# Softmax bias taken as negated row maxima, and every weight remainder computed on VectorE, in a two-layer block on eight cores

## What was changed

The score scale is applied when ScalarE copies q out of PSUM, no longer in the exponential. The row maxima are written negated straight into the bias tile, so the product that made the bias is gone, with its semaphore. The remainders that GpSimd made are put into VectorE's program: one ahead of the loop, the others in the loop, each after the maxima of its turn, in the turns in which ScalarE makes the hi part (`split_at` is `{0: wo 0, 1: wq 2, 2: wo 1, 5: wq 3, 7: wo 2, 11: wo 3}`, weight group by turn).

```diff
--- before.py
+++ after.py
@@ -466,16 +466,16 @@
         self.q = sb("q", [P, self.QS, T])
         self.probs = sb("probs", [P, 2, 6 * P])
         self.pt_a, self.pt_b = sb("pt_a", [P, 2, 2, 2 * P]), sb("pt_b", [P, 2, 2, P])
-        self.mx, self.nb, self.rs, self.ri = (sb(s, [P, 2, 4]) for s in ("mx", "nb", "rs", "ri"))
+        self.nb, self.rs, self.ri = (sb(s, [P, 2, 4]) for s in ("nb", "rs", "ri"))
         self.o_hi, self.o_lo = sb("o_hi", [P, self.OS, T], F32R), sb("o_lo", [P, self.OS, T], F32R)
         self.ps_s = banks[:, 0:4].rearrange("p (u h) n -> p u h n", u=2)
         self.ps_q, self.ps_t = banks[:, 4, 0:T], banks[:, 5]
 
         self.ps_tb, self.ps_o = banks[:, 6, 0:T], banks[:, 6, T:2 * T]
         self.ps_h = banks[:, 7].rearrange("p (t n) -> p t n", t=TT)
-        (self.q_made, self.q_taken, self.s_made, self.maxed, self.nb_made, self.exp_made, self.inverted, self.p_made,
+        (self.q_made, self.q_taken, self.s_made, self.nb_made, self.exp_made, self.inverted, self.p_made,
          self.ta_made, self.tb_made, self.pta_copied, self.ptb_copied, self.o_made, self.o_his, self.o_los, self.wo_made) = (
-            sem(s) for s in ("q_made", "q_taken", "s_made", "maxed", "nb_made", "exp_made", "inverted", "p_made",
+            sem(s) for s in ("q_made", "q_taken", "s_made", "nb_made", "exp_made", "inverted", "p_made",
                              "ta_made", "tb_made", "pta_copied", "ptb_copied", "o_made", "o_his", "o_los", "wo_made"))
 
         self.parts = [(h, slice(0, 2 * P), slice(2 * h * P, 2 * (h + 1) * P)) for h in range(2)]
@@ -546,7 +546,7 @@
         act.wait_ge(self.q_made, u + 1)
 
         wait_after(act, self.s_made, u - self.QS + 1)
-        self.nc.scalar.activation(self.q[:, u % self.QS], self.ps_q, ACT.Copy).then_inc(self.q_taken, 1)
+        self.nc.scalar.activation(self.q[:, u % self.QS], self.ps_q, ACT.Copy, scale=self.SCALE).then_inc(self.q_taken, 1)
 
     def exps(self, act, u):
         act.wait_ge(self.nb_made, u + 1)
@@ -554,7 +554,7 @@
         wait_after(act, self.tb_made, u - 1)
         for n, (h, src, dst) in enumerate(self.parts):
             op = self.nc.scalar.activation(self.probs[:, u % 2, dst], self.ps_s[:, u % 2, h, src], ACT.Exp, bias=self.nb[:, u % 2, n:n + 1],
-                                           scale=self.SCALE, accum_out=self.rs[:, u % 2, n:n + 1])
+                                           accum_out=self.rs[:, u % 2, n:n + 1])
         op.then_inc(self.exp_made, 1)
 
     def take_pt_a(self, act, u):
@@ -574,10 +574,8 @@
         dve.wait_ge(self.s_made, u + 1)
 
         wait_after(dve, self.exp_made, u - 1)
-        nc.vector.reduce_max(self.mx[:, u % 2, 0:2], ps[:, :, 0:T], axis=X)
-        nc.vector.reduce_max(self.mx[:, u % 2, 2:4], ps[:, :, T:T + P], axis=X).then_inc(self.maxed, 1)
-        dve.wait_ge(self.maxed, u + 1)
-        nc.vector.tensor_scalar(self.nb[:, u % 2], self.mx[:, u % 2], -self.SCALE, None, ALU.mult).then_inc(self.nb_made, 1)
+        nc.vector.reduce_max(self.nb[:, u % 2, 0:2], ps[:, :, 0:T], axis=X, negate=True)
+        nc.vector.reduce_max(self.nb[:, u % 2, 2:4], ps[:, :, T:T + P], axis=X, negate=True).then_inc(self.nb_made, 1)
 
     def normalize(self, dve, u):
         nc = self.nc
@@ -646,11 +644,10 @@
         IN0_AT = (7, 8)
 
         DT_AT, B_AT = Attention.NU - 5, Attention.NU - 4
-        ON_DVE = 3
         ld = [sem(f"ld{i}") for i in range(RAW)]
-        (ld_x, ld_small, ld_in0, w_his, w_los, w_los_pool, in0_his, in0_los, constants, xn_made, hn_made, x_turned, hn_turned, xn_his, hn_his, xn_los, hn_los,
+        (ld_x, ld_small, ld_in0, w_his, w_los, in0_his, in0_los, constants, xn_made, hn_made, x_turned, hn_turned, xn_his, hn_his, xn_los, hn_los,
          k_made, k_took, v_made, v_took, h_made, t_made, t_turned, t_taken, t_his, t_los, added, spread, w_halved) = (sem(s) for s in (
-            "ld_x", "ld_small", "ld_in0", "w_his", "w_los", "w_los_pool", "in0_his", "in0_los", "constants", "xn_made", "hn_made", "x_turned", "hn_turned",
+            "ld_x", "ld_small", "ld_in0", "w_his", "w_los", "in0_his", "in0_los", "constants", "xn_made", "hn_made", "x_turned", "hn_turned",
             "xn_his", "hn_his", "xn_los", "hn_los", "k_made", "k_took", "v_made", "v_took", "h_made", "t_made", "t_turned", "t_taken",
             "t_his", "t_los", "added", "spread", "w_halved"))
 
@@ -674,15 +671,12 @@
 
         def w_lo_done(eng, n):
 
-            if n < ON_DVE:
-                eng.wait_ge(w_los, n + 1)
-            else:
-                eng.wait_ge(w_los_pool, n - ON_DVE + 1)
-
-        def split_rest(engine, eng, n, done):
+            eng.wait_ge(w_los, n + 1)
+
+        def split_rest(dve, n):
             hi, lo = weights[n][1]
-            eng.wait_ge(w_his, n + 1)
-            engine.tensor_tensor(lo, raw[:, n % RAW], hi.bitcast(F32), ALU.subtract).then_inc(done, 1)
+            dve.wait_ge(w_his, n + 1)
+            nc.vector.tensor_tensor(lo, raw[:, n % RAW], hi.bitcast(F32), ALU.subtract).then_inc(w_los, 1)
 
         def turn_rows(pe, bank, src):
 
@@ -716,12 +710,6 @@
         @block.gpsimd
         def _(pool):
             mixer.pool_setup(pool)
-            for n in range(ON_DVE, NW - 1):
-                split_rest(nc.gpsimd, pool, n, w_los_pool)
-            for c in range(KH):
-                pool.wait_ge(in0_his, c + 1)
-                nc.gpsimd.tensor_tensor(in0[1][:, c], in_raw[:, c], in0[0][:, c].bitcast(F32), ALU.subtract).then_inc(in0_los, 1)
-            split_rest(nc.gpsimd, pool, NW - 1, w_los_pool)
             mixer.pool_starts(pool)
 
         @block.tensor
@@ -925,16 +913,16 @@
             for t in range(TT):
                 op = nc.vector.tensor_scalar(hn[:, t], xn[:, t], rstd2[:, t:t + 1], None, ALU.mult)
             op.then_inc(hn_made, 1)
-            split_rest(nc.vector, dve, 0, w_los)
+            split_rest(dve, 0)
             dve.wait_ge(hn_his, 1)
             for c in range(KH):
                 op = nc.vector.scalar_tensor_tensor(out=hn_lo[:, c], in0=by_half(banks[:, 1])[:, c], scalar=k["ln1_w"][:, c:c + 1],
                                                     in1=hn_hi[:, c].bitcast(F32), op0=ALU.mult, op1=ALU.subtract)
             op.then_inc(hn_los, 1)
-            split_rest(nc.vector, dve, 1, w_los)
+            split_rest(dve, 1)
             dve.wait_ge(xn_his, 1)
             nc.vector.tensor_tensor(xn_lo, by_half(banks[:, 0]), xn_hi.bitcast(F32), ALU.subtract).then_inc(xn_los, 1)
-            split_rest(nc.vector, dve, 2, w_los)
+            split_rest(dve, 2)
             nc.vector.tensor_copy(ident_bf[:], ident)
             nc.vector.tensor_copy(mask_bf[:, 0:T], k["mask"])
             nc.vector.tensor_copy(mask_bf[:, T:], k["mask"][:, P:]).then_inc(constants, 1)
@@ -943,6 +931,7 @@
             a.maxima(dve, 0)
             a.normalize(dve, 0)
             a.maxima(dve, 1)
+            split_rest(dve, 3)
             for u in range(a.NU):
                 if u > 0:
                     a.split_o(dve, u - 1)
@@ -951,6 +940,12 @@
                     a.normalize(dve, u + 1)
                 if u + 2 < a.NU:
                     a.maxima(dve, u + 2)
+                if u in split_at:
+                    split_rest(dve, split_at[u])
+                if u in IN0_AT:
+                    c = IN0_AT.index(u)
+                    dve.wait_ge(in0_his, c + 1)
+                    nc.vector.tensor_tensor(in0[1][:, c], in_raw[:, c], in0[0][:, c].bitcast(F32), ALU.subtract).then_inc(in0_los, 1)
                 if u == 3:
                     mixer.dve_negate(dve)
                 if u == B_AT:
```

## What the kernel has to compute

```python
q = (h @ wq).reshape(b, s, NH, D).transpose(0, 2, 1, 3)
k = (h @ wk).reshape(b, s, NKV, D).transpose(0, 2, 1, 3)
v = (h @ wv).reshape(b, s, NKV, D).transpose(0, 2, 1, 3)
...
scores = jnp.einsum('bhqd,bhkd->bhqk', q, k) / jnp.sqrt(jnp.float32(D))
causal = jnp.tril(jnp.ones((s, s), bool))
scores = jnp.where(causal, scores, jnp.finfo(scores.dtype).min)
attn = jax.nn.softmax(scores, axis=-1)
out = jnp.einsum('bhqk,bhkd->bhqd', attn, v)
out = out.transpose(0, 2, 1, 3).reshape(b, s, NH * D)
return out @ wo
```

## The kernel as it stood

| | us |
|---|---|
| time, median of 3 runs (lowest to highest) | 327.36 (326.99 to 328.14) |
| the profiled execution: its time; span of its slowest core | 326.89; 325.1 |
| spans of the eight cores | 320.1 to 325.1 |
| PE busy over the span | 274.6 (84%) |
| VectorE busy over the span | 163.9 (50%) |
| ScalarE busy over the span | 141.4 (43%) |
| GpSimd busy over the span | 25.4 (8%) |
| line 580, the 16 bias products, busy in sum | 10.7 |
| line 589, the 64 normalising products, busy in sum | 18.6 |
| line 723, GpSimd's two remainders of the mixer's input weight (1160 columns each), busy in sum | 5.4 |

### Profiler output for the unedited kernel

One profiled execution on the slowest core, in us unless ns is written; L12 is line 12 of the kernel. 1 busy time (PEld: TensorE's weight loads), 2 busy tenths in 40 slices (PEclk: granted clock), 3 DMA queues, 4 the chain that ended last, 5 costly groups with the idle time before them and its releaser, 6 DMA issues. The chain is left out here.

```text
span 325.1 us, 5169 instructions; the slowest of 8 cores (320.1 to 325.1 us)
## 1 busy us (share of the span) xinstructions
PE 274.6 (84%) x1898; PEld 225.5 (69%) x1898; DVE 163.9 (50%) x412; ACT 141.4 (43%) x360; POOL 25.4 (8%) x23
## 2 busy tenths in 40 slices
PE   0697889979778767899999999999960997999993
PEld 0685677657657664799999897999940674656682
DVE  2746778787665789013351164123324288880231
ACT  1757866866753765222223222022120677522230
POOL 0005222180200000000000000000002000000000
PEclk9999999999997967699999999999995599999999
DMA  7889800000096000156688788672772739200000
GB/s 155 291 220 319 305 21 0 2 0 3 8 293 226 0 3 0 65 175 222 207 274 284 262 253 247 225 255 94 276 277 84 323 69 316 90 0 2 3 0 16
DMA packets 13652, 47.64 MB, mean 147 GB/s; under 512 B 1320, under 2 KB 6712, under 8 KB 12344
## 3 DMA queue, kind: packets, MB, share of 16 engines
q1 hardware_dynamic: 13192, 45.99, 43.0%
q10 hardware_dynamic: 432, 1.28, 1.5%
HBM read 47.10 MB, written 0.17 MB: 145 GB/s over the span
## 5 line engine op out<-in xcount | busy, mean ns | idle before, releaser
L1074 PE MATMUL banks<-t_kv,t_raw 128*128 128x128 f32 x512 | 64.8, 281 | 1.6 <-PEq L2138 1.6
L1074 PEld LDWEIGHTS banks<-t_kv,t_raw 128*128 128x128 f32 x512 | 62.4, 196 | 4.8 <-issue 3.8
L1131 DVE TENSOR_TENSOR t_x_g<-t_x_r,banks 128x256 f32<-128x256 f32 x32 | 13.5, 422 | 68.7 <-ACT t_x_r L1119 68.6
L1119 ACT ACTIVATE t_x_r<-banks 128x256 f32<-128x256 f32 x32 | 12.3, 384 | 72.7 <-PE banks L1074 72.7
L1086 PE MATMUL banks<-t_raw,t_x_g 128*128 128x256 f32 x128 | 33.0, 381 | 0.1
L556 ACT ACTIVATE t_probs<-banks,t_nb 128x256 f32<-128x256 f32 (+1 forms) x64 | 26.0, 423 | 6.6 <-DVE t_nb L580 6.5
L1086 PEld LDWEIGHTS banks<-t_raw,t_x_g 128*128 128x128 f32 x128 | 21.9, 191 | 2.1 <-DVE t_x_g L1131 0.5
L685 POOL TENSOR_TENSOR t_early<-t_raw,t_early 128x1024 fp32r<-128x1024 f32 x7 | 16.7, 2382 | 62.8 <-ACT t_early L827 62.8
L589 DVE TENSOR_SCALAR t_probs<-t_probs,t_ri 128x256 f32<-128x256 f32 (+1 forms) x64 | 18.6, 355 | 0.6
L595 DVE COPY t_pt_b<-banks 128x256 f32<-128x256 f32 x16 | 6.8, 425 | 15.3 <-PE banks L531 15.3
L1835 DVE SCALAR_TENSOR_TENSOR t_x_g<-t_x_r,t_w_router,banks 128x176 f32<-128x176 f32 x16 | 5.6, 392 | 16.3 <-ACT t_x_r L1823 16.3
(11 more groups left out here) (334 smaller groups left out, 595.5 us busy)
## 6 DMA issues: line engine op xcount, KB each, us to landing
t_raw<-in_x_w SPq DMA_DIRECT2D x32, 768.0 KB, 5.1
t_raw<-in_x_w SPq DMA_DIRECT2D x4, 1088.0 KB, 5.7
t_x_raw<-in_x_w SPq DMA_DIRECT2D x4, 1088.0 KB, 10.8
t_raw<-in_wq_tiles SPq DMA_DIRECT2D x4, 512.0 KB, 10.6
t_raw<-in_wo_tiles SPq DMA_DIRECT2D x4, 512.0 KB, 6.7
t_in_raw<-in_in_w SPq DMA_DIRECT2D x1, 1344.0 KB, 14.6
t_in_raw<-in_in_w SPq DMA_DIRECT2D x1, 1160.0 KB, 10.9
t_s_delta<-in_delta SPq DMA_DIRECT2D x1, 1024.0 KB, 6.8
```

What stands on the lines that cost most here:

```text
L1074: mm = self.nc.tensor.matmul(self.ps_uv[s % 2][:, (i * JS0 + j) * CAP:(i * JS0 + j + 1) * CAP], raw[:, first:first + P], self.buf["x"][:, ...
L1119: self.nc.scalar.activation(self.buf["r"][:, s % 2], self.ps_uv[s % 2][:, 0:JS0 * CAP], ACT.Relu).then_inc(self.relued, 1)
L1131: self.nc.vector.tensor_tensor(self.buf["g"][:, s % 2], self.buf["r"][:, s % 2], self.ps_uv[s % 2][:, JS0 * CAP:], ALU.mult).then_inc(self ...
```

## Measured

The edit saved 1.6% of the run time.

The kernel with the change takes 322.22 us (median), against 327.42 us for the kernel before: a ratio of 0.9838, with a 95% interval of 0.9817 to 0.9859, so 1.6% faster, or 5.3 us by that ratio. Some executions of any kernel here run with a die at a lower clock; they are left out of every ratio.

A forecast was written before the change was run, and what follows sets the result against it. The prediction took TensorE to bound the attention loop, losing time only where VectorE is late; about 2.5 us of waits on probabilities and 1.7 on lo parts, 4.2 us together, would go, giving 323.2 us, range 320.6 to 326.2.

The forecast's parts named there:

- That VectorE was held, not busy: Attention loop: VectorE is held while GpSimd works; the bias product takes 170 ns at the median but up to 1591 ns.
- That the holding is the bias product's: Attention loop: the 16 bias products taken out sum to 10.7 us, of which 2.7 us is work and 8.0 us holding.
- That VectorE's load hardly changes: VectorE in the loop: loses 10.7 us of bias products, gains 11.4 us of remainders; the order changes, the load hardly.
- The sum: TensorE's waits on VectorE in the attention loop: 4.2 us go, from those on probabilities and lo parts.
- those on the probabilities: TensorE's waits on probabilities in the attention loop: of 4.3 us about 2.5 go.
- those on the lo part of the head outputs: TensorE's waits on lo parts in the attention loop: of 6.7 us about 1.7 go.
- those on the copied part: TensorE's waits on copies in the attention loop: 1.2 us, of which nothing goes.
- The rival of a slower kernel, 331 us,: Attention loop: holds were hidden; nine remainders delay the head output's lo part, 7.5 us against 16 x 0.23 saved; slower 0.06.
- That the stages behind keep the gain: Stages behind the attention loop: they start 4.2 us sooner, are bound by TensorE and so keep it.

## Looking back

### Why the prediction came out right, and where its sum was off

**Main cause.** The attention loop was slow because VectorE's products from SBUF to SBUF, and its subtractions of two SBUF tiles, wait until an instruction of GpSimd that is already running has ended. Before, GpSimd made nine weight remainders of 2.4 to 2.7 us inside the loop; in six turns the small bias product, 0.17 us of work, took 1.5 to 1.6 us, with the exponentials behind it, and in another turn four normalising products took 3.10 us instead of 1.01. The change took the product out and GpSimd's work away, and the loop (first to last transpose) fell from 77.1 to 72.1 us, which is 5.0 of the 5.3 us that the kernel gained. Three measurements show the cause, and not only that it fits: with GpSimd's remainders merely cut into two instructions each, ready no sooner, the longest bias product fell from 1591 to 395 ns and the kernel to 0.9924 of its time; with only those three of the nine remainders on VectorE that met one of its products, beside the bias change, the whole gain was there (0.9835, against 0.9838); and with throwaway subtractions on GpSimd added to the changed kernel, which nobody waits for, the loop went from 72.1 to 83 to 85 us, a part of it through TensorE's granted clock, which stood at 0.50 for 10.2 to 13.7 us of that loop. The gain is not that VectorE has one instruction less in a turn: with the remainders moved to VectorE and the bias product kept, the loop had 3.6 of the 5.0 us. Nor is it that the remainders are ready sooner: cut in two on GpSimd they were not, yet the kernel was faster, and with six of nine left there at 2.4 us the whole gain was there.

The Trainium skill's page "SBUF — State Buffer", section "Who interferes with whom", says that VectorE and GpSimd share one pair of SBUF ports as an exclusive lock held for a whole instruction, that scalar products between SBUF tiles and subtractions of two SBUF tiles can want it, and that reductions never do. The traces agree: products of 0.17 us became 1.59, remainders of 1.36 became 2.60, and reductions inside a remainder, which read PSUM here, kept their 0.68 and 0.41 us.

**That VectorE was held, not busy: right.** The prediction read it from one product that ended together with GpSimd's remainder, and from the distance of the median (170 ns) to the maximum (1591 ns).

**That the holding is the bias product's: too narrow.** The prediction counted 8.0 us of holding, all of it in the 16 products that are taken out. In the kernel before the normalising products were held too: the turn in which four of them took 3.10 us is 1.35 us shorter after the change (6.73 to 5.38), and just as short with the bias product kept. And with the bias half of the change alone and GpSimd's remainders left where they were, the kernel was no faster (0.9989, interval 0.9954 to 1.0023). The first eight turns gained 4.2 us, and then the faster loop ran its normalising products into the mixer weight's two remainders, 5.28 us back to back: four products of 1.01 us in sum took 4.57, TensorE idled 3.70 us, and its granted clock stood at 0.50, the 1.2 GHz level, for some 5 us after, so that one turn took 9.9 us, against 5.9 before. A hold belongs to the pair of instructions, not to the one that happens to meet it. The forecast did not suffer, as the change also takes GpSimd's work away, whatever it would have held.

**That VectorE's load hardly changes: right.** 11.3 us of remainders came to VectorE and 10.7 us of products left; with the remainders on VectorE and the bias product kept the loop still fell to 73.4 or 73.5 us on six of eight cores.

**The sum: 4.2 us predicted, 5.0 us of loop measured.** By TensorE's waits over the loop, those on the probabilities were to fall by 2.5 us and fell by 2.1 (4.3 to 2.2); those on the lo part of the head outputs were to fall by 1.7 and fell by 2.4 (6.7 to 4.3); those on the copied part were to stay and went from 0.6 to 0.8. Together they fell by 4.3 us, so close to 4.2 because the misses cancelled, which is luck. The mis-sized term is the lo part's: with the remainders on VectorE and the bias product kept these waits are 5.8 us, so the shorter hold in front of the lo part gave 0.9 us and not 1.7, while the bias product's own step, 0.17 us of work in each of 16 turns, which the sum gave nothing, is worth 1.5. The whole loop is 1.4 us shorter without that product (73.5 to 72.1). The other 0.7 us of the loop's 5.0 lie in none of the three waits; what they are is not shown.

**The rival of a slower kernel, 331 us,** had each remainder delay the lo part by more than the holds had. In the changed kernel TensorE does still wait for it (4.3 us in five turns, up to 1.6), but a remainder of 1.22 us that starts at once is shorter than what was left of one of 2.39 us on GpSimd (about 1.5 us where the bias product met it). One turn does show the rival's mechanism: where two remainders run back to back, TensorE waited 1.59 us and the turn took 6.1 us, against 5.2 before.

**That the stages behind keep the gain: right.** The loop gained 5.0 us and the kernel 5.3.

### What to carry to other kernels

Before giving GpSimd a piece of VectorE's work, look in VectorE's timeline for what runs beside it: here reductions and copies from PSUM kept their time, while SBUF-to-SBUF products and two-tile subtractions waited to the end of GpSimd's instruction, and it's the one on a chain that costs, however small. A row whose longest instruction is nine times its median at one and the same shape is the sign; cutting GpSimd's instruction in two is a cheap test. When a change only shortens the chain, ask what the faster loop will run into: with the bias product taken out and GpSimd's remainders left where they were, the first eight turns gained 4.2 us and the next one gave 4.0 back.

### What was not expected of the hardware

A held instruction shows as a long one, not as idle time: the bias product counts 10.7 us as busy time in the kernel before and 16 x 0.17 = 2.7 us of it is work, so VectorE's busy share was overstated. VectorE gets its turn between two instructions of GpSimd: with the mixer's remainders as four pieces back to back, four normalising products got through one at a time, each behind one piece (474 to 1506 ns each, 4.61 us in all). A small reciprocal between SBUF tiles, 128x4, was not held inside a running remainder (0.18 us at 68.54 us), though a product of the same shape was. The hold goes both ways: a subtraction of GpSimd that started 0.12 us into a remainder of VectorE took 2.86 us instead of 1.89. And a wait of TensorE can cost more than its length: 3.70 us idle were followed by some 5 us at a granted clock of 0.50.
